# Edge pass of a graph attention layer: chunk maxima spread and folded by 512-column products instead of 128-column ones

### What does this kernel compute?

```python
e = leaky_relu(a1[src] + a2[dst], 0.2)            # 103,125 edges, 8 heads
m = segment_max(e, dst)                           # per node and head
ex = exp(e - m[dst])
s = segment_sum(ex, dst)
out = segment_sum(ft[src] * (ex / s[dst]), dst)   # ft: 3125 x 8 x 32
```

### What does the change do?

- `spread_chunks`: the 8 transposes become 2 f32 products of 512 columns, `left` against the identity, repeated for 4 windows; the 8 bf16 products become 2 of 512 columns. The mask is now expanded on the moving side: `not_near`, 8 windows x 128 edges, is 1 on the row of a window where the edge isn't in it; the stationary side is a fixed `chunk_mask`. VectorE writes `not_near` (1024 columns) in `mask_chunks` where it wrote `nrow` (128 columns).
- `fold_chunks`: the 8 f32 products of 128 columns become 2 of 512: a matrix of ones against `own_tops`, a diagonal of the maxima for each window. VectorE writes `own_tops` (1024 f32 columns) in `chunk_tops`, after a drain; TensorE waits for it at a new semaphore, `tops_laid`.
- `not_near` and `own_tops` have one buffer, where `nrow` had two. ScalarE no longer prepares `emask` ahead of the loop; VectorE prepares `ones`, `own_window`, `chunk_mask` and `first_node`.

Per batch, `spread_chunks` goes from 32 TensorE records (weight loads and matmuls) to 12, and `fold_chunks` from 36 to 12.

```diff
@@ spread_chunks
-                for w in range(W8):
-                    nc.tensor.matmul(wide[:, w, :], left[b.side][:].rearrange("p j h -> p (j h)"), s.ident[:], start=w % 4 == 0, stop=False, is_transpose=True)
+                for w in range(0, W8, 4):
+                    nc.tensor.matmul(wide[:, w:w + 4, :], left[b.side][:].rearrange("p j h -> p (j h)"), bc(s.ident[:], 1, 4), start=True, stop=False)
                 pe.wait_ge(near_ready, b.count())
-                for w in range(W8):
-                    last = nc.tensor.matmul(wide[:, w, :], emask[:, w].rearrange("p j h -> p (j h)"), nrow[b.side][:], start=False, stop=w % 4 == 3)
+                for w in range(0, W8, 4):
+                    last = nc.tensor.matmul(wide[:, w:w + 4, :], chunk_mask[:].rearrange("p j h -> p (j h)"), not_near[:, w:w + 4, :], start=False, stop=True)
@@ fold_chunks
-                for w in range(W8):
-                    last = nc.tensor.matmul(wide2[:, w, :], mx[b.side][:, w:w + 1].broadcast_to([128, 128]), s.ident[:], start=False, stop=w % 4 == 3)
+                pe.wait_ge(tops_laid, b.count())
+                for w in range(0, W8, 4):
+                    last = nc.tensor.matmul(wide2[:, w:w + 4, :], ones[:], own_tops[:, w:w + 4, :], start=False, stop=True)
@@ scalar, ahead of the loop
-            nc.scalar.copy(emask[:], bc(s.nident[:].rearrange("p (j w) -> p w j", w=W8), 3, HEADS))
@@ mask_chunks
-                nc.vector.tensor_tensor(nrow[b.side][:], crow[b.side][:], first, ALU.not_equal).then_inc(near_ready, 1)
+                nc.vector.scalar_tensor_tensor(out=not_near[:], in0=bc(crow[b.side][:], 1, W8), scalar=column(first_node, b), in1=bc(own_window[:], 2, 128),
+                                               op0=ALU.not_equal, op1=ALU.mult).then_inc(near_ready, 1)
@@ chunk_tops
                 nc.vector.tensor_reduce(mx[b.side][:], wide, AX_X, ALU.max).then_inc(mx_ready, 1)
+                dve.drain()
+                nc.vector.tensor_tensor(own_tops[:], bc(s.ident[:], 1, W8), bc(mx[b.side][:], 2, 128), ALU.mult).then_inc(tops_laid, 1)
@@ vector, ahead of the loop
+            nc.vector.memset(ones[:], 1.0)
+            nc.vector.tensor_scalar(own_window[:], s.iota[:, 0:W8], s.part[:, 1:2], None, ALU.is_equal)
+            dve.drain()
+            nc.vector.tensor_scalar(chunk_mask[:], bc(of_chunk[:], 2, HEADS), -BIG, None, ALU.mult)
@@ set_windows
+                nc.vector.tensor_scalar(first_node[:], s.f0[:, 0:NBT], turn_at[:], None, ALU.add)
```

More of the change, by code:

```diff
@@ L492, in stage_flash @@
         flat_e = [o[:].rearrange("p j c -> p (j c)") for o in hot_e]
-        crow, nrow, bmask = two("crow", [128, 128]), two("nrow", [128, 128], BF16), two("bmask", [128, W8, CB], BF16)
-        emask = sb("emask", [128, W8, CB, HEADS], BF16)
+        crow, bmask = two("crow", [128, 128]), two("bmask", [128, W8, CB], BF16)
+        not_near, own_window = sb("not_near", [128, W8, 128], BF16), sb("own_window", [128, W8], F32)
+        chunk_mask = sb("chunk_mask", [128, CB, HEADS], BF16)
         left = two("left", [128, CB, HEADS])
-        mx = two("mx", [128, W8])
+        mx, own_tops = two("mx", [128, W8]), sb("own_tops", [128, W8, 128], F32)
+        ones = sb("ones", [128, 128], F32)
         src_hot, cell_hot, rows_to = sb("src_hot", [128, CB, 128], BF16), sb("cell_hot", [128, CB, CELLS], BF16), sb("rows_to", [128, CB // 2, 128], BF16)
@@ L509, in stage_flash @@
         fc, drel, crel = sb("fc", [128, NC], F32), sb("drel", [128, NC], F32), sb("crel", [128, NC], F32)
-        bfirst, slot = sb("bfirst", [128, NBT], F32), sb("slot", [128, NBT], F32)
+        bfirst, slot, first_node = [sb(n, [128, NBT], F32) for n in ("bfirst", "slot", "first_node")]
         base = sb("base", [1, NBT], I32)
@@ L515, in stage_flash @@
         hot_ready, row_ready, built, laid, last_ready = [sem(n) for n in ("hot_ready", "row_ready", "built", "laid", "last_ready")]
-        ends_out, numbered, cleared, placed_windows = [sem(n) for n in ("ends_out", "numbered", "cleared", "placed_windows")]
+        ends_out, numbered, cleared, placed_windows, tops_laid = [sem(n) for n in ("ends_out", "numbered", "cleared", "placed_windows", "tops_laid")]
         tops_in, tops_out, st_in, st_out = [sem(n) for n in ("tops_in", "tops_out", "st_in", "st_out")]
@@ L552, in _ @@
             open_counts(sp, windows, kept, near_ready, masks_ready, left_ready, spread, mx_ready, folded, top_ready, look_ready, fo_ready,
-                        brought, spots_ready, looked, arg_ready, ex_ready, ex_kept, msg_ready, summed, part_ready, placed, merged, last_ready)
+                        brought, spots_ready, looked, arg_ready, ex_ready, ex_kept, msg_ready, summed, part_ready, placed, merged, last_ready, tops_laid)
             for sem in (hot_ready, row_ready, built, laid):
```

### Where does the old version spend its time?

How to read it: one execution, slowest core, us unless ns; L and a number is a source line. 1 busy time by engine, 2 the same in 40 slices (tenths; PEclk the granted TensorE clock), 3 DMA queues, 4 the chain that set the end, 5 groups by cost and what they waited for, 6 DMA issues and landing times. The chain is left out here.

```text
span 2628.1 us, 37320 instructions
## 1 busy us (share of the span) xinstructions
PE 1731.6 (66%) x10023; PEld 1241.3 (47%) x10023; DVE 1251.8 (48%) x2638; ACT 1029.3 (39%) x2371; POOL 1067.3 (41%) x1178
## 2 busy tenths in 40 slices
PE   5355565565565566566566635598589996299985
PEld 4222332333333233233233323487379995288874
DVE  7555565566566566566556665211631025321114
ACT  3444554455455455455455423243320001132224
POOL 2655455455555555555545307233020103522221
PEclk9667677777677777777767765799699997599998
DMA  7344444444444444444444332576449962266644
GB/s 214 103 116 122 111 133 122 113 127 127 115 127 125 117 117 130 121 114 130 122 111 132 94 105 81 152 231 196 168 111 274 266 180 68 89 219 215 212 153 149
DMA packets 275020, 375.28 MB, mean 143 GB/s; under 512 B 64696, under 2 KB 213490, under 8 KB 274791
## 3 DMA queue, kind: packets, MB, share of 16 engines
q1 hardware_dynamic: 211648, 203.72, 28.1%
q0 software_dynamic: 50208, 141.48, 19.4%
q10 hardware_dynamic: 13078, 29.08, 3.2%
HBM read 247.01 MB, written 127.55 MB: 143 GB/s over the span
## 5 line engine op out<-in xcount | busy, mean ns | idle before, releaser
L546 POOL DMA_INDIRECT f_buf<-ftab,scol x806 | 766.2, 951 | 682.2 <-PE ps L671 416.1
L684 PE MATMUL ps<-f_buf,f_hot_e 128*32 128x272 f32 x1632 | 305.3, 551 | 417.7 <-issue 406.9
L684 PEld LDWEIGHTS ps<-f_buf,f_hot_e 128*32 128x32 f32 x1632 | 89.3, 133 | 606.8 <-issue 586.1
L773 ACT CAST f_stage<-ps 128x450 f16<-128x450 f32 x204 | 99.4, 538 | 584.7 <-remote 558.2
L877 DVE TENSOR_TENSOR f_cell_hot<-ps,hots 128x1800 bf16<-128x1800 f32 x155 | 314.0, 2029 | 3.5 <-issue 3.5
L657 PE MATMUL ps<-f_cell_hot,f_src_hot 128*128 128x450 bf16 x816 | 197.3, 376 | 137.5 <-issue 85.4
L894 DVE TENSOR_REDUCE f_bm<-ps 128x8 f32<-128x1024 f32 x51 | 62.4, 1224 | 460.8 <-remote 460.6
L763 ACT ACTIVATE f_rows_to<-iota,f_now_row 128x128 bf16<-128x128 f32 x816 | 249.6, 391 | 9.5 <-issue 9.3
L924 DVE TENSOR_TENSOR f_buf<-f_buf,ps 128x1024 f32<-128x1024 f32 x204 | 234.9, 1214 | 11.4 <-issue 10.7
L657 PEld LDWEIGHTS ps<-f_cell_hot,f_src_hot 128*128 128x128 bf16 x816 | 77.4, 103 | 234.7 <-issue 184.0
L1746 POOL DMA_INDIRECT ys<-y_y,y_to x68 | 66.4, 976 | 201.5 <-DVE y_y L1835 191.1
(11 more groups left out here) (432 smaller groups left out, 2999.5 us busy)
## 6 DMA issues: line engine op xcount, KB each, us to landing
y_wts<-in_L_ffn_w_dram SPq DMA_DIRECT2D x68, 512.0 KB, 4.1
xs<-zero_rows SPq DMA_DIRECT2D x33, 1032.0 KB, 21.8
counts<-f_stage SPq DMA_DIRECT2D x51, 450.0 KB
x_wts<-in_L_ffn_expert_w_dram SPq DMA_DIRECT2D x84, 256.0 KB
xs<-zero_rows SPq DMA_DIRECT2D x51, 403.1 KB
g_loaded<-counts ACTq DMA_DIRECT2D x10, 1350.0 KB, 14.8
f_buf<-ftab,scol POOLq DMA_INDIRECT x806
y_xr<-xs SPq DMA_DIRECT2D x34, 258.0 KB
```

The source lines that it names most:

```text
L546: nc.gpsimd.indirect_dma_start(out=buf[u][:, j, :], out_offset=None, in_=s.ftab, in_offset=bass.IndirectOffsetOnAxis(ap=s.scol[:, b * CB + ...
L684: last = nc.tensor.matmul(acc[quad * QUAD:(quad + 1) * QUAD, :], flat_e[b.side][:, at:at + QUAD], buf[b.slot][:, quad * QJ + r, :], start= ...
```

### What were the times without the change?

| | |
|---|---|
| median of 3 runs | 2607.41 us (2606.63 to 2612.21) |
| profiled execution: span from the first to the last instruction | 2628.1 us |
| mean granted TensorE clock | 0.784 of full |
| TensorE matmul busy | 1731.6 us (66%), 10023 records |
| VectorE, ScalarE, GpSimd busy | 1251.8 (48%), 1029.3 (39%), 1067.3 us (41%) |
| edge pass | about 60 to 1541 us of the span |

### What happened to the run time?

New time over old: 0.9741, so faster.

The changed kernel takes 2541.18 us (median of 4 runs, 2536.15 to 2543.95) where the one before took 2607.02 us beside it: 0.9741 of it, 95% interval 0.9722 to 0.976. That is 66 us less; 47 were forecast, and the time lies in the stated range and at the lower edge of the forecast's own (2541 to 2580). The two profiles differ by more, 2628.1 and 2539.2 us. So some 21 to 23 of these 89 us are not the change's. From here on runs are compared by their ratio to the kernel before in their own session.

The account below looks back on a forecast made before the run. Gathers plus GpSimd's wait for `bring`, prolonged by TensorE's late records, bound the kernel. 48 turns gave -53 us and the pass's ends +6, so -47: 2560 us, with a range of 2500 to 2625.

Parts of the forecast that it names:

- What bounds the pass: Edge pass: a batch costs 19.7 us of gathers plus GpSimd's 8.5 us gap for `bring`, about 28.2 us.
- the ends of the pass: First batch and last two batches, without the usual cover: VectorE's and the spread's extra time adds 6 us in all.
- Records come through late while gathers run: TensorE during a run of gathers: instructions start but their semaphores are withheld, until 3.45 us after the last gather.
- The rule of 64: TensorE's queue: it starts at most 64 records past the last one that came through.
- `folded` comes through before the release: Fold: `folded`, now 12th record, arrives at 859.3, 2.7 us before withheld semaphores all go on after the last gather.
- 1.1 us per turn "after the release": Once withheld semaphores go on, `keep_sums` starts 1.25 us later for 2.6 to 2.9; gain taken 1.1, 48 turns, -53 us.
- rival B: Fewer records also delay the withholding's onset; `sum_up` finishes early, `keep_sums` follows at 0.3 us: 2503 us; chance 0.15.
- A: The forecast itself: `folded` arrives before the withheld semaphores go on in most batches: 2560 us, 2541 to 2580; chance 0.45.
- `own_tops` and `not_near` at nothing: VectorE: the two writes end `messages` 2.2 us later, still 7.4 us before withheld semaphores go on; cost nothing.
- Spread: TensorE's spread: f32 products take 3.3 us against 1.95 for the transposes, +1.4, hidden under the gathers.
- Rival D: `count(after, 1)` falls into the withheld records, so ScalarE stands in `lay(after, 1)`: 76 us slower, 2683 us; chance 0.15.
- C: No gain: the gathers' end alone frees withheld semaphores, `folded` stays behind it; only `sum_up`'s left-over shrinks: 2606 us; chance 0.22.

Follow-up runs that it names:

- fold only: The kernel before with the new fold alone (12 TensorE records for 36, `own_tops`, `tops_laid`) and the old spread: 0.979 of the kernel before.
- tables in PSUM: The changed kernel with `own_tops` reading the identity and `not_near` its window table from PSUM, one SBUF input each: 0.9781 of the kernel before.
- 24 records behind `folded`: The changed kernel with 12 one-column products (24 records) added behind the fold's last product, which counts `folded` up: 0.9935 of the kernel before.
- `own_tops` on before: The kernel before, with VectorE writing `own_tops` after a drain and nobody reading it: 0.9941 of the kernel before.
- `bring` early and a pause: The changed kernel with `bring(nxt)` ahead of `place_sums(b)` and GpSimd waiting before its seventh gather until `own_tops` is written: 0.9502 of the kernel before, 2479.3 us.

### Why was the prediction right, point by point?

**What bounds the pass: right.** The time fell by what GpSimd's wait fell less what its gathers took longer; nothing else moved by more than the 2 us or so between 86, 87 and the two profiles. The 6 us that I put on for the ends of the pass don't show.

**Records come through late while gathers run: right.** Putting back 24 records of 0.44 us loses 2.0% of the time, some 50 us, 1 us per batch; no reading by TensorE's busy time gives that. The rule of 64 agrees with both turns above to 1.4 us. In the second the copy at 865.66 needs the 20th record from the fold's start; then 84 may have started, 28 of the fold and the counts and 56 of `sum_up`, that is 28 matmuls, and the 28th starts at 867.05. In the first the copy at 836.80 needs the 28th, and the 32nd matmul starts at 838.17. The rule was not tested by a run of its own.

**`folded` comes through before the release: right, and by much more than forecast.** The forecast had it 20.4 us after the batch's first gather (859.3 against 838.88), behind the last gather's end; in the second turn above `batch_tops` starts 14.7 us after it (859.55 against 844.82), 5.6 us ahead of that end. So the pace of 1.2 us per record, a mean over the whole stretch, was too slow for its beginning. `folded` isn't early in every run: in fold only and with the tables in PSUM, both of the session at 2629 us, `batch_tops` waits for `folded` in 19 and 23 of 45 turns, and whether the session or the kernel makes that difference no run separates. But I gave the gain to the wrong end. It isn't `batch_tops`' early start that pays: with 24 records behind `folded` it starts as early, and 2.0% are lost all the same. What pays is how many records stand ahead of the ends that are awaited last, the counts and `summed`.

**The term that was mis-sized: 1.1 us per turn "after the release".** I let 14 records come through whatever stood ahead of them, with 7 matmuls left and `keep_sums` 1.25 us after the release. In half the turns (23 of 46) nothing was left over but `summed` itself, which is rival B's state; in the others it was about A's. The wait fell by 2.75 us per batch between the profiles, some 2.3 of it the change's own. By my own signs that was B: a wait under 6.6 us was to mean it, and the idle time ahead of `lay(after, 2)`, which was to stay, halved. B's price was 2503 us. That the time came out at A's edge, 2541, is luck in part: the wait fell by twice what I forecast, and a stretch of the gathers that I had at nothing took 0.92 us of it back.

**`own_tops` and `not_near` at nothing: wrong as a step, nearly right as a sum.** VectorE did have the room (`batch_tops` doesn't wait). I asked who waits for VectorE and not what its operands share with GpSimd. The run of gathers, which I held at 19.7 us, grew by 0.92 us per batch, 43 us in all, and gave it back as records that came through: alone the write is worth -0.6%. The records without the stretch are worth 2.2% (tables in PSUM), the stretch without the records 0.6% (`own_tops` on before); together 2.8, and 2.6 were measured.

**Spread: right.** The f32 products are dearer than the transposes (3.50 us for 1.95), and the whole edit alone changes nothing: 1.0007. The price agrees with the Trainium skill, which wants logical transposes done as transposes and not as a standard matmul ("Perfetto Trace Analysis", section Optimizing Tensor Performance). Rival D, which needed it on the path, is out. C is out as well: `batch_tops` and `lay(after, 2)` part company.

**Open.** What it is between GpSimd's gathers and TensorE that withholds the records no run here shows: their issue and the transfers that they start were never parted, and the ends of matmuls are modelled in the profile, so that the matmuls themselves may be what is late. Nor does one show why `summed` stays back until 1.6 to 3 us after the last gather even when all else is through. Whether the spread's 20 records are worth nothing or half a per cent isn't settled.

### What carries over to other kernels?

When an engine waits for a semaphore whose instruction has long been recorded as ended, count the records between the two and not their duration: here 12 products of one column, 24 records, cost 1 us per batch and took 0.44. Before costing a VectorE instruction at nothing under another engine's work, look where its inputs lie: here two in SBUF held GpSimd's gathers up, and one in PSUM did not. And once a step comes early, look again at what was ordered behind it: moving `bring` was worth another 2%. When a time comes out as forecast, compare the terms: here two of them were off by about as much, one each way.

### What did the runs show that I had not expected?

- A stall of GpSimd amid its gathers can make the kernel faster: an unused write of 1.23 us by VectorE, which stretches one gather in 16 from 0.95 to 1.51 us, takes 0.6% off the time, and after a pause of 1.5 us all of `sum_up` runs amid gathers at its full pace.
- With `bring` early and a pause, two stops of 2.4 and 2.7 us (the latter in 38 of 46 turns) stand where there was one of about 8: 2479.3 us against 2606.11.
